# f32 instead of bf16 for the comparison tables and the small one-hots of the pair counts

## What was changed

The three tables and the two small one-hots become f32, and the tables are filled from `iota` instead of `iotab`. `lo` and `both`, which PE reads, stay bf16, as do the pair tables.

```diff
-        self.lows, self.highs, self.offs = (s.sb(x, [P, n, PB], BF16) for x, n in (("lows", P), ("highs", NT), ("offs", Q)))
-        self.lo, self.hi, self.off = (s.sb(x, [P, 2, n, PB], BF16) for x, n in (("lo", P), ("hi", NT), ("off", Q)))
+        self.lows, self.highs, self.offs = (s.sb(x, [P, n, PB]) for x, n in (("lows", P), ("highs", NT), ("offs", Q)))
+        self.lo = s.sb("lo", [P, 2, P, PB], BF16)
+        self.hi, self.off = (s.sb(x, [P, 2, n, PB]) for x, n in (("hi", NT), ("off", Q)))
         self.both = s.sb("both", [P, 2, NT, Q, PB], BF16)
...
         for table, size in ((self.lows, P), (self.highs, NT), (self.offs, Q)):
-            w = v.tensor_copy(table[:, :, :], bc(self.k["iotab"][:, 0:size], [P, size, PB], 2))
+            w = v.tensor_copy(table[:, :, :], bc(self.k["iota"][:, 0:size], [P, size, PB], 2))
         w.then_inc(self.filled, 1)
```

## The program it belongs to

```python
def _graph_conv(h, W, b, src, dst, out_norm, in_norm, n):
    h = h * out_norm[:, None]
    h = h @ W
    msg = jnp.take(h, src, axis=0)
    agg = jax.ops.segment_sum(msg, dst, num_segments=n)
    return jax.nn.relu(agg * in_norm[:, None] + b)
h = _graph_conv(features, W1, b1, src, dst, out_norm, in_norm, n)
h = _graph_conv(h, W2, b2, src, dst, out_norm, in_norm, n)
```

## The kernel as it stood

| what | value |
|---|---|
| time, median of 3 | 4104.82 us (4098.56 to 4108.77) |
| profiled execution, its own time | 4096.31 us |
| span of its profile | 4094.4 us |
| busy in the whole span | PE 2494.7, VectorE 2477.8, ScalarE 1462.6, GpSimd 1920.2 us |
| GpSimd's first and last scatter of the stage begin at | 2735.4 and 3346.1 us |
| busy from 2742 to 3346 us (604 us) | PE 434.70, VectorE 319.75, ScalarE 125.44, GpSimd 478.78 us |
| granted TensorE clock from 2742 to 3346 us | 0.61 |

### Its profile

The page is one execution under the profiler, slowest core; times in us unless marked ns, Lnnn a source line. Parts: engine busy times, 40 slices in busy tenths (PEclk is TensorE's granted clock), DMA queues, the critical chain, the costliest instruction groups (busy, mean ns, idle before and its releaser), DMA issues. The chain is left out here.

```text
span 4094.4 us, 71486 instructions
## 1 busy us (share of the span) xinstructions
PE 2494.7 (61%) x18024; PEld 1959.9 (48%) x18024; DVE 2477.8 (61%) x8545; ACT 1462.6 (36%) x4177; POOL 1920.2 (47%) x2090
## 2 busy tenths in 40 slices
PE   1333332577777457735985666547767756549598
PEld 1333332456556357633445555546666645424345
DVE  8677677566666677754777777755555545540302
ACT  0666663111111169821015656512222239710100
POOL 0777772477776047800017777727777750000000
PEclk9999999788888789957986666665665569869798
DMA  2000000566665023203762211124444435324152
GB/s 98 22 15 14 15 15 20 131 157 154 157 155 137 6 85 101 82 0 150 299 250 53 53 53 52 50 66 137 141 153 136 140 122 145 88 82 191 56 201 97
DMA packets 421245, 417.51 MB, mean 102 GB/s; under 512 B 99568, under 2 KB 387312, under 8 KB 409488
## 3 DMA queue, kind: packets, MB, share of 16 engines
q1 hardware_dynamic: 311072, 267.76, 20.5%
q0 software_dynamic: 53248, 89.99, 8.3%
q10 hardware_dynamic: 56816, 58.40, 4.1%
HBM read 249.99 MB, written 165.97 MB: 102 GB/s over the span
## 5 line engine op out<-in xcount | busy, mean ns | idle before, releaser
L1538 POOL DMA_INDIRECT rel_rows<-relation,rel_idx x416 | 397.0, 954 | 517.5 <-DVE rel_away L1409 391.0
L1968 POOL DMA_INDIRECT messages<-spread_msg,spread_to x416 | 485.1, 1166 | 207.4 <-issue 117.4
L883 POOL DMA_INDIRECT score_rows<-left,score_ends x416 | 413.6, 994 | 257.0 <-issue 118.3
L592 POOL DMA_INDIRECT records<-sort_rec,sort_place x416 | 406.7, 978 | 244.6 <-issue 130.5
L1160 PE MATMUL conv_acc<-conv_dense,kept_cuts 128*128 128x512 bf16 (+1 forms) x1500 | 315.9, 373 | 39.8 <-DMA conv_dense<-dense 39.8
L1115 ACT CAST spread_stage<-spread_counts 128x800 bf16<-128x800 f32 x152 | 125.4, 825 | 484.4 <-PE spread_counts L1104 484.4
L1576 PE MATMUL rel_acc<-rel_hot,rel_rows 128*128 128x128 f32 x832 | 178.6, 382 | 193.1 <-issue 117.5
L1938 PE MATMUL spread_z<-spread_win,spread_hot 128*128 128x128 f32 x832 | 194.6, 408 | 156.3 <-DVE spread_hot L1897 154.6
L470 PE MATMUL sort_got<-sort_base_hi,sort_oht 128*128 128x25 bf16 x416 | 35.8, 182 | 361.2 <-ACT sort_oht L496 361.2
L1938 PEld LDWEIGHTS spread_z<-spread_win,spread_hot 128*128 128x128 f32 x832 | 170.5, 303 | 168.4 <-DVE spread_hot L1897 168.0
L1576 PEld LDWEIGHTS rel_acc<-rel_hot,rel_rows 128*128 128x128 f32 x832 | 154.0, 277 | 201.0 <-issue 140.0
(11 more groups left out here) (410 smaller groups left out, 7290.4 us busy)
## 6 DMA issues: line engine op xcount, KB each, us to landing
relation<-relation_out SPq DMA_DIRECT2D x50, 1280.0 KB
conv_dense<-dense SPq DMA_DIRECT2D x18, 3200.0 KB
dense<-spread_stage ACTq DMA_DIRECT2D x19, 1600.0 KB, 5.8
avg_rows<-messages SPq DMA_DIRECT2D x52, 516.0 KB
score_win<-right SPq DMA_DIRECT2D x416, 64.0 KB
leftsrc<-score_rows ACTq DMA_DIRECT2D x52, 512.0 KB, 3.3
gat_rows<-leftsrc SPq DMA_DIRECT2D x52, 512.0 KB
spread_win<-table SPq DMA_DIRECT2D x416, 64.0 KB
```

What stands on the lines that cost most here:

```text
L592: pool.indirect_dma_start(out=d["records"][:, :], out_offset=bass.IndirectOffsetOnAxis(ap=place[:, p, u:u + 1], axis=0), in_=rec[:, p, u, ...
L883: pool.indirect_dma_start(out=rows[:, h, u, :], out_offset=None, in_=d["left"][:, :], in_offset=bass.IndirectOffsetOnAxis(ap=ends[:, h, u: ...
L1538: pool.indirect_dma_start(out=rows[:, h, u, :], out_offset=None, in_=d[table][:, :], in_offset=bass.IndirectOffsetOnAxis(ap=idx[:, h, u:u ...
L1968: pool.indirect_dma_start(out=d["messages"][:, :], out_offset=bass.IndirectOffsetOnAxis(ap=to[:, h, u:u + 1], axis=0), in_=msg[:, h, u, :] ...
```

## Forecast, written ahead of the run

GpSimd's chain of 416 scatters was taken to bound the stretch where the change acts. Stall removed -82, VectorE's pace +35 and tables' filling +3 gave -44 us, or 4061 us, 4022 to 4098 us in 8 of 10 cases.

## On the chip

New time over old: 1.0334, so slower.

| | before | changed |
|---|---|---|
| time, median | 4104.65 us (4098.56 to 4108.77, 4 runs) | 4241.49 us (4238.83 to 4242.35, 4 runs) |
| profiled execution, its own time | 4096.31 us | 4241.42 us |
| span of its profile | 4094.4 us | 4239.5 us |
| the 416 scatters, busy in sum | 485.1 us | 630.4 us |
| first to last scatter's start | 2735.4 to 3346.1, 610.7 us | 2736.7 to 3492.6, 755.9 us |

The changed kernel takes 1.0334 times as long, with a 95% interval of 1.0316 to 1.0351. The forecast was 4061 us, faster; it is 137 us slower. The span grew by 145.1 us, and the spread stage's scatters alone account for it: their sum of durations grew by 145.3 us, and so did the way from the first to the last (145.2).

A forecast was written before the change was run, and what follows sets the result against it.

The forecast's parts named there:

- What bounds the stretch: From 2735 to 3347 us, GpSimd's chain of 416 scatters sets the time: 611 us, 82 of them stalls coinciding with one-hots.
- the double-speed form holds GpSimd up and the f32 form does not: Spread stage: f32 one-hot instructions in place of bf16 should remove most of the scatters' 82 us stall; summed as -82 us.
- VectorE's new length: Spread stage: a VectorE batch takes 9.2 us in place of 4.9, making about 483 us of work against GpSimd's 528.
- The 35 us given back for VectorE's pace: Spread stage: VectorE, with waits for PE's products in between, will partly set the pace; +35 us.
- The tables' filling: Ahead of the first scatter: filling the tables adds some 3 us, once.
- The named way to the other side: Longer f32 instructions hold GpSimd as bf16 ones do: stall 82 to about 155 us, time about 4180; slower by over 0.3%: 0.11.

## Looking back

### Why the prediction was wrong

**What bounds the stretch: right.** The prediction said that GpSimd's chain of 416 scatters sets the stage's time, and that 82 us of it are lost to VectorE's one-hots. In six kernels (the two compared and four variants) the span is that of the kernel before plus the change of that loss, the time that scatters take above 0.97 us each, within 3 us: for the changed kernel 4094.4 + 145.3 = 4239.7 against 4239.5 us.

**The failed step: "the double-speed form holds GpSimd up and the f32 form does not".** This is the main cause of the miss. The f32 form holds it up as well, and for longer. A scatter that begins while VectorE compares or multiplies two SBUF tensors makes no headway until that instruction ends, and ends 0.84 us after it, in bf16 and in f32 (a few in bf16 stood through the next instruction too). The change made the comparison last 4.42 in place of 2.28 us and the product 3.48 in place of 1.81 us, so the lost time rose from 82 to 227 us, and the kernel went from 4104.65 to 4241.49 us. The sum had this term as -82 us, the whole loss, where the words were "most of" it; it was +145 us. Two runs show it by intervention. With the same f32 work cut into instructions of about 1 us the kernel took 4120.1 us, 121 us less, since two scatters instead of one get through under each of the two pieces of work. With the kernel before kept all in bf16 and its comparison made 4.41 us long, it took 4183.79 us, 79 us more than before.

**How the misreading came about.** The support was a mean: the score stage's gathers took 0.99 us on average beside f32 work, near their undisturbed time. The mean hid both how short the VectorE instructions there are and which of them matter. Its timeline in the kernel before shows the same hold:

```profile
1004.74 0.69 DVE L858 TENSOR_REDUCE early_alpha<-score_lk 128x512 f32 x1 [0.15 <-DVE score_lk L856]
1004.98 0.94 POOL L883 DMA_INDIRECT score_rows<-left,score_ends  x1 [0.30 <-issue]
...
1010.96 0.69 DVE L854 SCALAR_TENSOR_TENSOR score_lk<-score_lk 128x512 f32<-128x512 f32 x1 [4.88 <-ACT score_lk L944]
1011.23 1.24 POOL L883 DMA_INDIRECT score_rows<-left,score_ends  x1 [0.30 <-issue]
```

The gather under the reduction, of one input, takes 0.94 us; the one that begins under an f32 instruction with two SBUF inputs (both of them `score_lk`) takes 1.24 us and ends 0.82 us after it. By that form an instruction of 0.69 us costs a gather about 0.6 us at most, so the mean stays low. Of the 64 gathers that began under the f32 products (692 ns each) of that stage, 61 ended 0.81 to 0.83 us after the product; the other three began in its last 0.07 us and lost nothing. That row was there to be read before the change was run.

**VectorE's new length: right, and idle.** A batch was to go from 4.9 to 9.2 us, and it did (the four instructions sum to 9.16); VectorE was to be busy 483 us in the stage and was for 484. The 35 us given back for VectorE's pace did not arise: it still waited 208 us for landed scatters. **The tables' filling**, put at 3 us, cost nothing: 2.29 us for the large one, as before, so that `tensor_copy` of these 4096 elements is as fast in f32 as in bf16.

**The named way to the other side: right in kind, too small in size.** The prediction named as its rival that the longer instructions hold GpSimd as the bf16 ones do; it had the stall grow in proportion to VectorE's time, from 82 to 155 us, and 4180 us. The loss is not proportional: each caught scatter loses what is left of the instruction less about 0.13 us. In the changed kernel one scatter a batch lost 3.7 of the comparison's 4.42 us and one lost 2.1 of the product's 3.48, so nearly all of the added length was lost: VectorE's batch grew by 4.3 us and the loss by 145.3 / 38 = 3.8 us.

The Trainium skill's page "SBUF — State Buffer", section "Who interferes with whom", says that VectorE and GpSimd share a port pair as an exclusive lock, and that a VectorE instruction with two SBUF inputs contends with a GpSimd instruction that reads SBUF. The runs agree in that a scatter that begins under such an instruction waits for its end, loses less when the instruction is cut up, and does so in bf16 and f32 alike. They show no exclusion over the whole of a scatter: at the start of all 38 products of the changed kernel a scatter was under way, each was done within 0.93 us, and the products kept their 3.48 us. That a scatter counts as such a reader would follow from its list of places, a tile in SBUF; no run here isolates that.

### What to carry to other kernels

When GpSimd issues indirect DMAs that set the pace, look for VectorE instructions beside them that are long and read two SBUF tensors, or one at about double speed, and judge them by length and not by type: here the cost of one was nearly its remaining time for the scatter that it caught, in bf16 and f32 alike. Halving such an instruction's time (bf16 at double speed) or cutting it into pieces of about 1 us both help, and lengthening it costs even where VectorE is a third idle. Whether one engine disturbs another is read from single instructions in the timeline, where one ends relative to the other, and not from a group's mean in a stage with instructions of another length.

### What the runs showed of the hardware

- A held scatter proceeds at the change from one VectorE instruction to the next and finishes its 0.84 us under the second, which isn't slowed by it (3.48 us). Now and then it misses the change: with the low table back in bf16 one scatter lasted 7.3 us, and with the long bf16 comparison one began under it and lasted through the whole next product too (6.68 us):

```profile
3213.97 4.42 DVE L1093 TENSOR_TENSOR spread_lo<-kept_pair_lo,spread_lows 128x8192 bf16<-128x8192 bf16 x1
3214.29 6.68 POOL L1970 DMA_INDIRECT messages<-spread_msg,spread_to  x1 [0.30 <-issue]
...
3218.31 1.82 DVE L1096 TENSOR_TENSOR spread_both<-spread_off,spread_hi 128x3200 bf16<-128x3200 bf16 x1
```

- The figures fit a scatter with a part near its start and one near its end that can be stopped separately. An instruction with two SBUF tensors stops it at its start only (0.84 us to go when it resumes); the f32 comparison with one SBUF tensor, in 2.35 us, stopped it at its end too (0.12 us to go, 29 scatters).
- One SBUF input as such did not hold a gather: all 28 gathers that began under the f32 reductions of one tensor (512 elements in 0.69 us) took 0.94 to 0.95 us, their undisturbed time. The one-input comparison that held scatters ran at 1.74 elements a nanosecond. No run changes the speed alone.
- One f32 operand is enough to take a two-tensor instruction of 4096 elements from 2.28 to 4.42 us, while the same f32 table against one number a partition takes 2.35 us. The Trainium skill's page "VectorE: DVE Perf Modes", section "Mode 2×_2P — use both read ports for one tensor", says that an instruction with one SBUF tensor can read it through both ports, two results a cycle, in f32 too; the 2.35 us agree, and so does that it held scatters, as an instruction that occupies both ports would.
